# The bias of a graph layer's edge products: from a matmul of TensorE to an add of VectorE

## The chip, the cores and the metric

One core of a Trainium2 chip runs the whole program. The metric is the device time of one execution in microseconds. Of each kernel several executions are timed, and one more is taken with the hardware profiler.

## What is computed

A graph layer over 100,000 nodes of 256 features and 25,000 edges, followed by a residual and a layer norm. The edges come sorted by `dst`. Cut to what matters:

```python
t1 = feat @ W1
msg = t1[src] + feat[src] * feat[dst] @ W2
msg = msg / (sqrt(out_deg[src]) * sqrt(out_deg[dst]))[:, None]
agg = segment_sum(msg, dst)
embed = where(in_cnt[:, None] > 0, t1 + agg, 0) + b
embed = leaky_relu(embed, 0.01)
embed = embed / max(norm(embed, axis=1), 1e-12)
return layernorm(x + embed)
```

A node without an incoming edge gets `leaky_relu(b)`, normed, as its embedding: the same row for all such nodes.

## The kernel before, in words

The work has two kinds of steps, in an order written out by hand in the list `order` (lines 96 to 103). Every engine walks that list and does its own part of each step, so each engine's instructions stand in that order; semaphores make one engine wait for another.

**Dense steps** (0 to 99). All rows of `x` are treated as if they had no incoming edge. A chunk is 1,024 rows, eight to a partition; there are 98. SyncE loads a chunk into one of seven slots of `xy`. VectorE adds the constant row to it (L674, `ps_cst` in PSUM), takes the statistics (L708, L683) and the scale (L717, L697). ScalarE norms the rows (L461) and issues the store (L477). In the first dense steps a histogram of `src` is counted as well, from one-hot tiles, whose square root gives the degrees; GpSimd then looks up two degrees an edge (L399).

**Pair steps** (0 to 107). The edges are cut into 197 tiles of 127, two to a pair, so there are 99 pairs. A pair passes through the engines over ten steps; at step q the engines work on pairs q, q-1, ... as follows, and the numbers are those of the code:

- GpSimd gathers the rows of `x` at the edges' sources into `xs` (L380) and at their destinations into `xd` (L391), far ahead.
- VectorE builds `match` (L737): for each edge, the weights at the edges of the tile with the same destination.
- TensorE carries a running row from the tile before (`carried`, L856, with ScalarE's copy `carry`, L518), forms the sums over equal destinations, turned (`sums`, L867), and turns the destination rows (`turn`, L880). ScalarE copies these (L524).
- VectorE forms sum and product of the two (`combine`, L748 and L749) into `ab`.
- TensorE multiplies both by W1 and W2 (`products`, L895) into one PSUM bank of the pair, `ps_e[q]`. The bias comes first into that bank: a product of three rows of ones with the bias, split into three bf16 parts (`ones3`, `bias3`, L889).
- ScalarE copies the bank to `z` (`copy_emb`, L531), VectorE takes the leaky maximum in place (L790), ScalarE sums the squares (L541, L548), VectorE adds the normed embedding to `xd` (L809) and takes statistics (L819, L802), and ScalarE norms (`edge_norm`, L560).
- GpSimd scatters the rows of `xd` to the output (`scatter`, L410).

Twelve pair steps, 0 to 11, stand between dense steps; from pair step 12 on, only pair steps follow. These are called the dense stage and the edge stage below. GpSimd's queue is written out on its own: look-ups and early gathers first, then a wait for all dense stores, because a scatter overwrites a dense row, and then a loop over the pairs: scatter pair p, gather the sources of pair p + 28 and the destinations of pair p + 32:

```python
            for slot in range(NX):
                pool.wait_ge(s_store[slot], 16 * (-(-(STEPS - slot) // NX)))
            for p in range(PAIRS):
                scatter(p)
                if p >= 2 and is_pair(p + XLEAD):
                    gather_sources(p + XLEAD)
                if p >= 2 and is_pair(p + DLEAD):
                    gather_dests(p + DLEAD)
```

The PSUM banks of the products rotate: three for pairs 0 to 8, then a fourth, which held the constant row. `products` waits for `s_y`, the end of L809, of the pair that used the bank before.

Of the kernel before, what the change touches and what calls it, by code (L numbers as in the profile page):

```python
# [19 lines left out]
def gnn_resnorm(nc, x, src, dst, w1, w2, b, out):  # L20
# [8 lines left out]
    P = 128  # L29
# [84 lines left out]
    with ctx:  # L114
# [12 lines left out]
        ident = sb("ident", [P, P])  # L127
        w_sb = sb("w_sb", [P, 2, KB, D])
        eps = sb("eps", [P, 1])
        ones3 = sb("ones3", [3, P], BF16)  # L130
        bias3 = sb("bias3", [3, 2, D], BF16)

        cols = sb("cols", [P, 3, TILES])
        tix = sb("tix", [P, TILES, 2], I32)
# [25 lines left out]

        with ExitStack() as shared:
            iota_i = sb("iota_i", [P, LO + HC], I32, stack=shared)
            bb = sb("bb", [P, D], stack=shared)
            csq = sb("csq", [P, D], stack=shared)
            cst = sb("cst", [P, D], stack=shared)
            cn = sb("cn", [P, 4], stack=shared)
            split_f = sb("split_f", [1, 2, D], stack=shared)
            split_h = sb("split_h", [1, 3, D], BF16, stack=shared)
            rows_i = sb("rows_i", [P, 3, 2, P], I32, stack=shared)
            rows_f = sb("rows_f", [P, 3, 2, P], stack=shared)  # L170
            rows_k = sb("rows_k", [P, 2, P], stack=shared)
            cols_i = sb("cols_i", [P, 2, TILES], I32, stack=shared)
            hilo_i = sb("hilo_i", [P, 2, 2, TILES], I32, stack=shared)
            same = sb("same", [P, TILES], stack=shared)
# [40 lines left out]
        s_keys = sem("s_keys")  # L215
        s_cols = sem("s_cols")
        s_csq = sem("s_csq")
        s_split = sem("s_split")
        s_bias3 = sem("s_bias3")
        s_first = sem("s_first")  # L220
        s_rix = sem("s_rix")

# [29 lines left out]
        s_sums = sem("s_sums")  # L252
        s_ab = sem("s_ab")
        s_emb = sem("s_emb")
        s_z = sem("s_z")
        s_leaky = sem("s_leaky")
        s_sq = sem("s_sq")
# [32 lines left out]
        @block.sync  # L290
        def _(sp):
            def load(c):
                slot = c % NX
                pc, rc = parts(c)
                if c >= NX:
                    sp.wait_ge(s_store[slot], 16 * (c // NX))
                sp.dma_start(xy[0:pc, slot, 0:rc, :].rearrange("p r d -> p (r d)"),
                             x_left if pc == PL else x_chunks[c]).then_inc(s_load[slot], 16)

            def load_keys(q):  # L300
                if q >= NK:
                    sp.wait_ge(s_match, q - NK + 1)
                sp.dma_start(kr[:, q % NK, :, :].rearrange("p t e -> p (t e)"),
                             keys[bass.ds(q * 2 * P, 2 * P)].rearrange("(o e) -> o e", o=1).to_broadcast([P, 2 * P])
                             ).then_inc(s_kr[q % NK], 16)

            with nc.allow_non_contiguous_dma(reason="a few columns of indices"):
                sp.dma_start(first_ix[:, :], bass.AP(tensor=dst.tensor, offset=TE - 1, ap=[[1, P], [TE, NF]])
                             ).then_inc(s_first, 16)
            sp.dma_start(bb[:, :], b.rearrange("(o d) -> o d", o=1).to_broadcast([P, D])).then_inc(s_bias, 16)  # L310
            sp.wait_ge(s_zero, 1)
            for k, (vec, on) in enumerate(((src, 0), (dst, 0), (dst, 1))):
                def shifted_rows(first, tiles, width):
                    return bass.AP(tensor=vec.tensor, offset=first * TE - 1 + on, ap=[[TE, tiles], [1, width]])
                sp.dma_start(rows_i[0:1, k, 0, 1 - on:P],
                             vec[0:P - 1 + on].rearrange("(o e) -> o e", o=1)).then_inc(s_rows, 16)
                sp.dma_start(rows_i[1:P, k, 0, :], shifted_rows(1, TOP - 1, P)).then_inc(s_rows, 16)
                sp.dma_start(rows_i[0:REST - 2, k, 1, :], shifted_rows(TOP, REST - 2, P)).then_inc(s_rows, 16)  # L318
                sp.dma_start(rows_i[REST - 2:REST - 1, k, 1, 0:E_LAST + 1 - on],
                             shifted_rows(USED - 1, 1, E_LAST + 1 - on)).then_inc(s_rows, 16)  # L320
            for c in range(AHEAD):
                load(c)
            sp.wait_ge(s_split, 1)
            for k in range(3):
                for h in range(2):
                    sp.dma_start(bias3[k:k + 1, h, :], split_h[0:1, k, :]).then_inc(s_bias3, 16)
            sp.wait_ge(s_rows_f, 2)
            sp.dma_start(keys[0:TOP * P].rearrange("(t e) -> t e", e=P), rows_k[:, 0, :]).then_inc(s_keys, 16)
            sp.dma_start(keys[TOP * P:TILES * P].rearrange("(t e) -> t e", e=P), rows_k[0:REST, 1, :]).then_inc(s_keys, 16)

            def dense_step(c):
                if is_chunk(c + AHEAD):
                    load(c + AHEAD)

            def pair_step(q):
                if is_pair(q + NK):
                    load_keys(q + NK)

            for kind, n in order:
                if kind == "dense":  # L340
                    if n == 6:
                        sp.dma_start(w_sb[:, 0, :, :], w1.rearrange("(k p) n -> p k n", p=P)).then_inc(s_w, 16)
                        sp.dma_start(w_sb[:, 1, :, :], w2.rearrange("(k p) n -> p k n", p=P)).then_inc(s_w, 16)
                        sp.wait_ge(s_keys, 32)
                    if n == LS + 2:
                        sp.wait_ge(s_table, 32)
                        sp.wait_ge(s_hist, BATCHES)
                        for q in range(NK):
                            load_keys(q)
                    dense_step(n)  # L350
                else:
                    pair_step(n)
            for slot in range(NX):
                sp.wait_ge(s_store[slot], 16 * (-(-(STEPS - slot) // NX)))

        @block.gpsimd
        def _(pool):
            nc.gpsimd.memset(rows_i[:, 0, :, :], PAD_SRC)
            nc.gpsimd.memset(rows_i[:, 1, :, :], PAD_DST)
            nc.gpsimd.memset(rows_i[:, 2, :, :], PAD_DST + 1)  # L360
            nc.gpsimd.memset(ones3[:, :], 1.0)
            nc.gpsimd.memset(eps[:, :], LN_EPS)
            nc.gpsimd.memset(ident[:, :], 0.0).then_inc(s_zero, 1)
            pool.wait_ge(s_zero, 1)
# [55 lines left out]
                ).then_inc(s_xdin[t % 8], 16)  # L420
            pool.wait_ge(s_rix, 2)
            pool.wait_ge(s_keys, 32)
            pool.wait_ge(s_bias3, 96)
            for p in range(XP):
                gather_sources(p)
                gather_dests(p)
# [22 lines left out]
        def _(act):  # L449
# [75 lines left out]
                                     ACT.Copy).then_inc(s_xdt, 1)  # L525

            def copy_emb(q):
                act.wait_ge(s_emb, q + 1)
                if q >= NZ:
                    act.wait_ge(s_leaky, q - NZ + 1)  # L530
                nc.scalar.activation(z[:, q % NZ, :, :].rearrange("p h d -> p (h d)"), ps_e[q][:, :],  # L531
                                     ACT.Copy).then_inc(s_z, 1)
# [58 lines left out]
        def _(dve):  # L591
            done = [0]

            def setup(ins):
# [3 lines left out]

            nc.vector.memset(look[:, USED:TILES, :], 1.0)
            dve.wait_ge(s_bias, 16)  # L600
            setup(nc.vector.tensor_copy(split_h[:, 0, :], bb[0:1, :]))
            nc.vector.scalar_tensor_tensor(out=cst[:, :], in0=bb[:, :], scalar=SLOPE, in1=bb[:, :],
                                           op0=ALU.mult, op1=ALU.max).then_inc(s_leakyb, 1)
            setup(nc.vector.tensor_tensor(split_f[:, 0, :], bb[0:1, :], split_h[:, 0, :], ALU.subtract))
            setup(nc.vector.tensor_copy(split_h[:, 1, :], split_f[:, 0, :]))
            setup(nc.vector.tensor_tensor(split_f[:, 1, :], split_f[:, 0, :], split_h[:, 1, :], ALU.subtract))
            nc.vector.tensor_copy(split_h[:, 2, :], split_f[:, 1, :]).then_inc(s_split, 1)
            dve.wait_ge(s_iota, 1)
            setup(nc.vector.tensor_copy(iota_h[:, :], iota_i[:, :]))
            dve.wait_ge(s_csq, 2)  # L610
# [141 lines left out]
            def pair_step(q):  # L752
# [2 lines left out]
                weighed.update(need)  # L755
                for g in need:
                    edge_weights(g)
                if is_pair(q - 6):
                    m = q - 6
                    dve.wait_ge(s_norm, m + 1)  # L760
                    if m >= NS:
                        dve.wait_ge(s_unit, m - NS + 1)
                    nc.vector.tensor_scalar(nrc[:, m % NS, :], nrm[:, m % NS, :], 1e-12, None, ALU.max).then_inc(s_clamp, 1)  # L763
# [69 lines left out]
        def _(pe):  # L833
# [49 lines left out]
            def products(q):  # L883
# [2 lines left out]
                    pe.wait_ge(s_y, max(k for k in range(q) if ring[k] == ring[q]) + 1)  # L886
                if q == first_on_cst:
                    pe.wait_ge(s_added, STEPS)
                nc.tensor.matmul(ps_e[q][:, :], ones3[:, :], bias3[:, :, :].rearrange("p h d -> p (h d)"),  # L889
                                 start=True, stop=False)  # L890
                for h in range(2):
                    acc = ps_e[q][:, h * D:(h + 1) * D]
                    for m in range(2):
                        for k in range(KB):
                            last = nc.tensor.matmul(acc, ab[:, q % NA, m, h, k, :], w_sb[:, m, k, :],  # L895
                                                    start=False, stop=(h == 1 and m == 1 and k == KB - 1))
                last.then_inc(s_emb, 1)

            def pair_step(q):
# [11 lines left out]
                    products(q - 3)  # L911

            pe.wait_ge(s_w, 32)
            pe.wait_ge(s_bias3, 96)
            pe.wait_ge(s_clip, 1)
            for kind, n in order:
                if kind == "pair":
# [26 lines left out]
```

## Time and profile before

| | us |
|---|---|
| median of 3 runs | 1294.57 (1293.98 to 1295.43) |
| the profiled execution | 1294.23 |
| its span in the profile | 1292.4 |
| VectorE busy in the span | 1039.9 (80%) |
| GpSimd busy | 951.3 (74%) |
| ScalarE busy | 887.5 (69%) |
| TensorE busy | 760.9 (59%) |

The span runs from the first instruction to the last; 1.8 us of the execution's time lie around it. A share over the span is a mean over stages with different limits, so a stage is read by itself. An engine's idle time stands with what released it; "issue" is time in which it waited for nothing that the profile shows. A line that handles float32 matmuls shows twice as many records as instructions. GpSimd's rows are the issue of an indirect DMA; its data land later.

### The profile page before, as it was taken

To read this page: it belongs to the slowest core of one execution; us is meant where nothing else is said; L and a number is where in the kernel's file an instruction comes from. 1 tells how busy PE (TensorE), PEld (TensorE's weight loads), DVE (VectorE), ACT (ScalarE), POOL (GpSimd) and SP (SyncE) were. 2 spreads that over 40 slices of the span, in tenths; PEclk is the share of its full clock that TensorE was granted. 3 is DMA by queue.
4 is the path that set the end of the run, shared out by engine and by line. 5 is a ranking of instruction groups with operands and counts; after the bars stand their busy time and mean duration, and the time that the engine had idled before them with its cause. 6 is when DMAs were issued, how large, how long until landed. Compare 5 with 4: busy or idle time off the path is not lost.

```text
span 1292.4 us, 16662 instructions
## 1 busy us (share of the span) xinstructions
PE 760.9 (59%) x3665; PEld 512.4 (40%) x3665; DVE 1039.9 (80%) x3683; ACT 887.5 (69%) x2231; POOL 951.3 (74%) x998
## 2 busy tenths in 40 slices
PE   1967000021122322233208999999999999999991
PEld 0433000010011111121105667776666666677770
DVE  4976999999999999999995666666666666666663
ACT  2998778778777877788786555555555555555553
POOL 4777777777777777777755777777777777777775
PEclk9998555555566666666658999999999999999996
DMA  6456899999999999999973333434434334444321
GB/s 243 157 196 224 325 415 397 367 389 358 372 380 375 366 362 340 352 334 346 352 283 115 101 110 111 116 114 116 118 118 118 120 118 120 121 120 119 113 96 67
DMA packets 87052, 292.93 MB, mean 227 GB/s; under 512 B 28801, under 2 KB 43498, under 8 KB 62120
## 3 DMA queue, kind: packets, MB, share of 16 engines
q1 hardware_dynamic: 31608, 116.46, 25.7%
q10 hardware_dynamic: 14368, 102.81, 19.3%
q0 software_dynamic: 40976, 72.60, 18.6%
q8 instruction: 30, 0.49, 0.2%
q14 instruction: 70, 0.57, 0.1%
HBM read 168.18 MB, written 128.72 MB: 230 GB/s over the span
## 4 chain that ended last, share of the span: by engine, by line
DVE 42%; PE 41%; ACT 7%; DMA 3%; POOL 3%; issue 2%; SPq 1%; ACTq 0%; POOLq 0%; DVEq 0%
PE ps L895 22%; DVE bst L708 18%; DVE xy L674 16%; PE ps L867 6%; PE ps L856 6%; ACT oh_hi L488 5%; DVE mv L683 4%; DMA out_dram<-xd,six 3%; PE ps L880 3%; POOL out_dram L410 3%; ACT xy L461 2%; PE ps L889 2%; PE ps L847 1%; DVE rstd L717 1%; SPq L318 1%
## 5 line engine op out<-in xcount | busy, mean ns | idle before, releaser
L399 POOL DMA_INDIRECT look<-degree_root_table,tix x394 | 372.0, 944 | 120.1 <-issue 120.1
L461 ACT ACTIVATE xy<-xy,nmr,rstd 128x256 f32<-128x256 f32 (+1 forms) x783 | 404.4, 587 | 73.9 <-DVE nmr L697 70.4
L895 PE MATMUL ps<-w_sb,ab 128*128 128x256 f32 x1584 | 388.9, 401 | 0.0
L856 PE MATMUL ps<-xs,match 128*1 128x256 f32 x394 | 123.8, 397 | 444.9 <-ACT xs L518 286.7
L895 PEld LDWEIGHTS ps<-w_sb,ab 128*128 128x128 f32 x1584 | 307.4, 199 | 66.2 <-issue 24.5
L708 DVE BATCH_NORM_STATS2 bst<-xy 128x6 f32<-128x256 f32 (+1 forms) x783 | 267.0, 405 | 0.0
L410 POOL DMA_INDIRECT out_dram<-xd,six x197 | 197.6, 1003 | 78.4 <-issue 52.8
L380 POOL DMA_INDIRECT xs<-in_x_dram,rix x197 | 191.7, 973 | 71.2 <-issue 58.6
L674 DVE TENSOR_TENSOR xy<-xy,ps 128x2048 f32<-128x2048 f32 x98 | 223.2, 2278 | 0.0
L391 POOL DMA_INDIRECT xd<-in_x_dram,rix x185 | 175.8, 950 | 56.4 <-issue 56.4
L856 PEld LDWEIGHTS ps<-xs,match 128*1 128x1 f32 x394 | 17.3, 80 | 497.0 <-issue 496.3
L531 ACT ACTIVATE z<-ps 128x512 f32<-128x512 f32 x99 | 59.1, 597 | 188.3 <-PE ps L895 184.1
L763 DVE TENSOR_SCALAR nrc<-nrm 128x2 f32<-128x2 f32 x99 | 20.0, 202 | 140.1 <-ACT nrm L548 140.1
L867 PE MATMUL ps<-match,xs 128*128 128x128 f32 x792 | 117.3, 292 | 0.0
L518 ACT ACTIVATE xs<-ps 1x256 f32<-1x256 f32 x197 | 73.1, 371 | 64.3 <-PE ps L856 62.8
L867 PEld LDWEIGHTS ps<-match,xs 128*128 128x128 f32 x792 | 98.3, 195 | 44.2 <-issue 43.2
L748 DVE TENSOR_TENSOR ab<-ps,xdt 128x512 f32<-128x512 f32 x99 | 68.4, 691 | 50.5 <-PE ps L895 50.4
L560 ACT ACTIVATE xd<-xd,enm,ers 128x256 f32<-128x256 f32 x198 | 106.3, 584 | 0.0
L488 ACT ACTIVATE oh_hi<-iota_h,step_at 128x392 f16<-128x392 f16 x157 | 81.2, 606 | 19.4 <-DVE step_at L636 17.2
L847 PE MATMUL ps<-oh_hi,oh_lo 128*128 128x392 f16 x394 | 77.2, 355 | 26.7 <-ACT oh_hi L488 17.6
L809 DVE SCALAR_TENSOR_TENSOR xd<-ps,unit,xd 128x256 f32<-128x256 f32 x198 | 83.5, 463 | 0.0
L541 ACT ACTIVATE sq<-ps 128x256 f32<-128x256 f32 x198 | 73.5, 371 | 11.3 <-DVE ps L790 8.1
(81 smaller groups left out, 909.7 us busy)
## 6 DMA issues: line engine op xcount, KB each, us to landing
xy<-in_x_dram SPq DMA_DIRECT2D x97, 1024.0 KB, 8.6
out_dram<-xy ACTq DMA_DIRECT2D x97, 1024.0 KB, 8.3
kr<-edge_keys SPq DMA_DIRECT2D x99, 128.0 KB, 3.2
look<-degree_root_table,tix POOLq DMA_INDIRECT x394, 5.8
xs<-in_x_dram,rix POOLq DMA_INDIRECT x197, 2.9
out_dram<-xd,six POOLq DMA_INDIRECT x197, 2.4
xd<-in_x_dram,rix POOLq DMA_INDIRECT x185, 2.9
xy<-in_x_dram SPq DMA_DIRECT2D x1, 672.0 KB, 6.2
```

Source lines behind the costliest of these rows:

```text
L380: nc.gpsimd.indirect_dma_start(xs[:, t % KX, :], None, x, bass.IndirectOffsetOnAxis(ap=rix[:, t, 0:1], axis=0)).then_inc(s_xsin[t % 8], 16)
L391: nc.gpsimd.indirect_dma_start(xd[:, t % KD, :], None, x, bass.IndirectOffsetOnAxis(ap=rix[:, t, 1:2], axis=0)).then_inc(s_xdin[t % 8], 16)
L399: nc.gpsimd.indirect_dma_start(look[:, t, k:k + 1], None, table, bass.IndirectOffsetOnAxis(ap=tix[:, t, k:k + 1], axis=0)).then_inc(s_look ...
L410: nc.gpsimd.indirect_dma_start(out, bass.IndirectOffsetOnAxis(ap=six[:, t, 0:1], axis=0), xd[:, t % KD, :], None, bounds_check=last_row, o ...
L461: ins = nc.scalar.activation(xy[0:pc, slot, r, :], xy[0:pc, slot, r, :], ACT.Identity, scale=rstd[0:pc, slot, r:r + 1], bias=nmr[0:pc, slo ...
L488: last = nc.scalar.activation(oh_hi[:, k % HB, t % HT, :], iota_h[:, LO:LO + HC], ACT.Sign, bias=step_at[:, t:t + 1])
L560: ins = nc.scalar.activation(xd[:, t, :], xd[:, t, :], ACT.Identity, scale=ers[:, q % NS, h:h + 1], bias=enm[:, q % NS, h:h + 1])
L674: nc.vector.tensor_tensor(rows, rows, ps_cst[0:pc, :, :].to_broadcast([pc, rc, D]), ALU.add).then_inc(s_added, 1)
L708: ins = nc.vector.bn_stats(bst[0:pc, c % 2, r, :], xy[0:pc, slot, r, :])
L856: nc.tensor.matmul(ps_c, match[:, t // 2 % NM, t % 2, 0:1], xs[:, t % KX, :], start=True, stop=True).then_inc(s_csum, 1)
L867: last = nc.tensor.matmul(ps_s[q % 2][:, at:at + P], xs[:, t % KX, k * P:(k + 1) * P], match[:, q % NM, h, :], start=True, stop=True)
L895: last = nc.tensor.matmul(acc, ab[:, q % NA, m, h, k, :], w_sb[:, m, k, :], start=False, stop=(h == 1 and m == 1 and k == KB - 1))
```

## The change

The bias product L889, its operands `ones3` and `bias3`, the split into three parts and the six small DMAs that placed them are gone. The bias stays in SBUF on all partitions (`bb`). At the head of its part of pair step q VectorE waits for the products of pair q-4 and adds the bias to that pair's bank in place, for both tiles in one instruction. `copy_emb` on ScalarE, in the same step, waits for that add (`s_biased`) instead of for the products. The first product of each tile now starts its accumulation.

```diff
-            sp.wait_ge(s_split, 1)
-            for k in range(3):
-                for h in range(2):
-                    sp.dma_start(bias3[k:k + 1, h, :], split_h[0:1, k, :]).then_inc(s_bias3, 16)
...
-            nc.gpsimd.memset(ones3[:, :], 1.0)
...
-            pool.wait_ge(s_bias3, 96)
             for p in range(XP):
                 gather_sources(p)
...
             def copy_emb(q):
-                act.wait_ge(s_emb, q + 1)
+                act.wait_ge(s_biased, q + 1)
...
-            setup(nc.vector.tensor_copy(split_h[:, 0, :], bb[0:1, :]))
...
-            setup(nc.vector.tensor_tensor(split_f[:, 0, :], bb[0:1, :], split_h[:, 0, :], ALU.subtract))
-            setup(nc.vector.tensor_copy(split_h[:, 1, :], split_f[:, 0, :]))
-            setup(nc.vector.tensor_tensor(split_f[:, 1, :], split_f[:, 0, :], split_h[:, 1, :], ALU.subtract))
-            nc.vector.tensor_copy(split_h[:, 2, :], split_f[:, 1, :]).then_inc(s_split, 1)
...
                 for g in need:
                     edge_weights(g)
+                if is_pair(q - 4):
+                    m = q - 4
+                    dve.wait_ge(s_emb, m + 1)
+                    both = ps_e[m][:, :].rearrange("p (h d) -> p h d", h=2)
+                    nc.vector.tensor_tensor(both, both, bb[:, :, :].to_broadcast([P, 2, D]), ALU.add).then_inc(s_biased, 1)
                 if is_pair(q - 6):
...
-                nc.tensor.matmul(ps_e[q][:, :], ones3[:, :], bias3[:, :, :].rearrange("p h d -> p (h d)"),
-                                 start=True, stop=False)
...
-                                                    start=False, stop=(h == 1 and m == 1 and k == KB - 1))
+                                                    start=(m == 0 and k == 0), stop=(m == 1 and k == KB - 1))
```

In the order of VectorE's instructions, the last pair step of the dense stage (step 11) reads before:

```order
L697 SCALAR_TENSOR_TENSOR nmr<-mv,rstd 128x8
L763 TENSOR_SCALAR nrc<-nrm 128x2
L769 RECIPROCAL ers<-esd 128x2
L737 TENSOR_SCALAR match<-kr,cols,weight 128x128 x2
L781 RECIPROCAL unit<-nrc 128x2
L785 SCALAR_TENSOR_TENSOR enm<-emv,ers 128x2
L790 SCALAR_TENSOR_TENSOR ps<-ps,z 128x512
L748 TENSOR_TENSOR ab<-ps,xdt 128x512
```

and with the change, whose lines have other numbers:

```order
L681 SCALAR_TENSOR_TENSOR nmr<-mv,rstd 128x8
L746 TENSOR_TENSOR ps<-ps,bb 128x512
L752 TENSOR_SCALAR nrc<-nrm 128x2
L758 RECIPROCAL ers<-esd 128x2
L721 TENSOR_SCALAR match<-kr,cols,weight 128x128 x2
L770 RECIPROCAL unit<-nrc 128x2
L774 SCALAR_TENSOR_TENSOR enm<-emv,ers 128x2
L779 SCALAR_TENSOR_TENSOR ps<-ps,z 128x512
L732 TENSOR_TENSOR ab<-ps,xdt 128x512
```

The add L746 stands ahead of the clamp, the match and the leaky maximum of the step. Eight of the 99 adds stand before the last dense step on VectorE.

## Rows read from the trace of the kernel before

**Rows 1.** Stretch, length, busy of PE, PEld, DVE, ACT, POOL; clock, DMA share.

```profile
225.00:640.00 415.00, 100.85 (x351) 63.97 (x351) 412.99 (x1427) 327.76 (x713) 313.58 (x333) 0.58 0.96 361
692.00:1250.00 558.00, 558.00 (x2816) 390.84 (x2816) 379.93 (x1335) 327.79 (x1025) 425.63 (x435) 1.00 0.38 114
```

**Rows 2.** Timeline, TensorE in a steady step: start us, us, engine, line, what.

```profile
999.80 0.38 PE L889 MATMUL ps<-bias,ones 3*128 3x512 bf16 x1
...
1005.82 0.59 PE L856 MATMUL ps<-xs,match 128*1 128x256 f32 x2
...
1006.34 0.39 PE L889 MATMUL ps<-bias,ones 3*128 3x512 bf16 x1
...
1006.66 3.72 PE L895 MATMUL ps<-w_sb,ab 128*128 128x256 f32 x16
```

**Rows 3.** Groups by line, GpSimd, 686 to 1283 us: busy, mean ns | idle before.

```profile
L410 POOL DMA_INDIRECT out_dram<-xd,six x197 | 197.6, 1003 | 78.4 <-issue 52.8 <-ACT xd L560 21.3 <-DMA out_dram<-xd,six 4.3
L380 POOL DMA_INDIRECT xs<-in_x_dram,rix x137 | 134.5, 981 | 41.8 <-issue 40.6 <-PE ps L867 0.9 <-DMA out_dram<-xd,six 0.3
L391 POOL DMA_INDIRECT xd<-in_x_dram,rix x129 | 122.2, 947 | 39.3 <-issue 39.3
```

**Rows 4.** Timeline, GpSimd: its first scatter, the one that waited, the last.

```profile
686.50 1.02 POOL L410 DMA_INDIRECT out_dram<-xd,six  x1 [18.15 <-ACT xd L560]
...
1270.84 0.98 POOL L410 DMA_INDIRECT out_dram<-xd,six  x1 [0.76 <-ACT xd L560]
...
1281.15 0.98 POOL L410 DMA_INDIRECT out_dram<-xd,six  x1 [0.30 <-issue]
```

**Rows 5.** Timeline, the end of the dense stage.

```profile
676.39 0.16 DVE L697 SCALAR_TENSOR_TENSOR nmr<-mv,rstd 96x7 f32<-96x7 f32 x1
...
678.01 3.55 ACT L461 ACTIVATE xy<-xy,nmr,rstd 96x256 f32<-96x256 f32 x7 [0.42 <-ACT xy L461]
...
681.59 0.34 ACTq L477 DMA_DIRECT2D out_dram<-xy  x1
```

**Rows 6.** Timeline, VectorE in a pair's step of the dense stage.

```profile
584.16 0.69 DVE L790 SCALAR_TENSOR_TENSOR ps<-ps,z 128x512 f32<-128x512 f32 x1
584.76 0.68 DVE L748 TENSOR_TENSOR ab<-ps,xdt 128x512 f32<-128x512 f32 x1
```

**Rows 7.** VectorE's waits from 225 to 640 us: total us, times, longest.

```profile
DVE rstd L717 <- ACT std L470: 1.9, 1, 1.9
```

**Rows 8.** Timeline, VectorE and ScalarE in a steady step.

```profile
1003.88 0.60 ACT L531 ACTIVATE z<-ps 128x512 f32<-128x512 f32 x1 [2.04 <-PE ps L895]
...
1003.97 0.69 DVE L748 TENSOR_TENSOR ab<-ps,xdt 128x512 f32<-128x512 f32 x1 [0.55 <-PE ps L895]
...
1004.40 0.37 ACT L518 ACTIVATE xs<-ps 1x256 f32<-1x256 f32 x1
```

**Rows 9.** Timeline and DMA issues, slack of scatters and gathers.

```profile
693.39 1.07 ACT L560 ACTIVATE xd<-xd,enm,ers 128x256 f32<-128x256 f32 x2
...
707.07 1.02 POOL L410 DMA_INDIRECT out_dram<-xd,six  x1 [0.30 <-issue]
...
1195.47 0.97 POOL L380 DMA_INDIRECT xs<-in_x_dram,rix  x1 [0.30 <-issue]
...
1226.05 0.59 PE L856 MATMUL ps<-xs,match 128*1 128x256 f32 x2
...
xs<-in_x_dram,rix POOLq DMA_INDIRECT x197, 2.9
```

**Rows 10.** Timeline, the start, around the six small DMAs of the bias.

```profile
15.85 4.01 SPq L326 DMA_DIRECT2D bias<-split_h  x6
...
19.15 0.56 DVE L616 CAST rows_f<-rows_i 128x768 f32<-128x768 int32 x1 [9.79 <-DMA rows_i<-in_dst_dram]
...
30.39 0.95 POOL L380 DMA_INDIRECT xs<-in_x_dram,rix  x1 [11.44 <-DMA edge_keys<-rows_k]
```

**Rows 11.** The page, groups by line: the look-ups, nearly all in the dense stage.

```profile
L399 POOL DMA_INDIRECT look<-degree_root_table,tix x394 | 372.0, 944 | 120.1 <-issue 120.1
```

More of the change, by code:

```diff
@@ L129, in gnn_resnorm @@
         eps = sb("eps", [P, 1])
-        ones3 = sb("ones3", [3, P], BF16)
-        bias3 = sb("bias3", [3, 2, D], BF16)
+        bb = sb("bb", [P, 1, D])
         cols = sb("cols", [P, 3, TILES])
@@ L162, in gnn_resnorm @@
             iota_i = sb("iota_i", [P, LO + HC], I32, stack=shared)
-            bb = sb("bb", [P, D], stack=shared)
             csq = sb("csq", [P, D], stack=shared)
@@ L166, in gnn_resnorm @@
             cn = sb("cn", [P, 4], stack=shared)
-            split_f = sb("split_f", [1, 2, D], stack=shared)
-            split_h = sb("split_h", [1, 3, D], BF16, stack=shared)
             rows_i = sb("rows_i", [P, 3, 2, P], I32, stack=shared)
@@ L217, in gnn_resnorm @@
         s_csq = sem("s_csq")
-        s_split = sem("s_split")
-        s_bias3 = sem("s_bias3")
         s_first = sem("s_first")
@@ L254, in gnn_resnorm @@
         s_emb = sem("s_emb")
+        s_biased = sem("s_biased")
         s_z = sem("s_z")
@@ L309, in _ @@
                              ).then_inc(s_first, 16)
-            sp.dma_start(bb[:, :], b.rearrange("(o d) -> o d", o=1).to_broadcast([P, D])).then_inc(s_bias, 16)
+            sp.dma_start(bb[:, 0, :], b.rearrange("(o d) -> o d", o=1).to_broadcast([P, D])).then_inc(s_bias, 16)
             sp.wait_ge(s_zero, 1)
@@ L600, in _ @@
             dve.wait_ge(s_bias, 16)
-            setup(nc.vector.tensor_copy(split_h[:, 0, :], bb[0:1, :]))
-            nc.vector.scalar_tensor_tensor(out=cst[:, :], in0=bb[:, :], scalar=SLOPE, in1=bb[:, :],
+            nc.vector.scalar_tensor_tensor(out=cst[:, :], in0=bb[:, 0, :], scalar=SLOPE, in1=bb[:, 0, :],
                                            op0=ALU.mult, op1=ALU.max).then_inc(s_leakyb, 1)
-            setup(nc.vector.tensor_tensor(split_f[:, 0, :], bb[0:1, :], split_h[:, 0, :], ALU.subtract))
-            setup(nc.vector.tensor_copy(split_h[:, 1, :], split_f[:, 0, :]))
-            setup(nc.vector.tensor_tensor(split_f[:, 1, :], split_f[:, 0, :], split_h[:, 1, :], ALU.subtract))
-            nc.vector.tensor_copy(split_h[:, 2, :], split_f[:, 1, :]).then_inc(s_split, 1)
             dve.wait_ge(s_iota, 1)
@@ L913, in _ @@
             pe.wait_ge(s_w, 32)
-            pe.wait_ge(s_bias3, 96)
             pe.wait_ge(s_clip, 1)
```

## The prediction, made before the changed kernel ran

> **What bounds the kernel now.** I read four views: busy time by stretch, the timeline of a steady step, GpSimd's groups, and GpSimd's timeline.
>
> The stretches show two stages with different limits. From 225 to 640 us, the dense stage, VectorE is busy for 412.99 of 415.00 us. From 692 to 1250 us, the edge stage, TensorE is busy for all 558.00 us and GpSimd for 425.63, which is 76% [rows 1]. That looks like a TensorE bound, and the timeline of a step agrees: the bias product L889 starts at 999.80 and again at 1006.34, so a pair takes 6.54 us of TensorE, with no idle time before any matmul [rows 2].
>
> But a share of busy time leaves out the gap between two DMAs on GpSimd. From 686 to 1283 us GpSimd issues 197 scatters, 137 source gathers and 129 destination gathers: 463 DMAs, 454.3 us busy and 159.5 us idle [rows 3]. One wait of 18.15 us stands before the first scatter. The rest, 141.4 us over 462 gaps, is 0.31 us each, and nearly all of it is put down to "issue", to nothing that the profile shows [rows 3, 4]. So GpSimd runs one unbroken chain, about 1.29 us a DMA: 454.3 + 141.4 = 595.7 us, and from the first scatter at 686.50 to the end of the last one at 1282.13 it is 595.6 us [rows 4]. In all of it one gap is longer than its neighbours: 0.76 us before the scatter at 1270.84, where it waited for ScalarE's edge norm, so 0.46 us more than 0.30 [rows 4]. The span ends 10.3 us after GpSimd's last DMA.
>
> So two chains run side by side in the edge stage and arrive within half a microsecond of each other: TensorE's, with VectorE and ScalarE behind it, and GpSimd's. While GpSimd gathers, a pair takes six DMAs, 7.7 us of it against TensorE's 6.54. Towards the end only two scatters a pair are left, and it catches up.
>
> What starts GpSimd's chain is the end of the dense stage. Its first scatter waits until all dense rows are stored. VectorE's last step at 676.39 lets ScalarE norm the last rows from 678.01. The last store is issued at 681.59, and the scatters begin at 686.50 [rows 4, 5].
>
> **The change part by part.**
>
> *The bias product leaves TensorE.* From L889's start to that of the first product behind it are 0.32 us [rows 2]. Pairs 9 to 98 come after the dense stage, so at most 90 x 0.32 = 28.8 us leave TensorE's chain. I cost this at 0.46 us, not 28.8: only the one longer gap goes, because GpSimd's 463 DMAs are untouched. The earlier products lie in the dense stage, where TensorE waits anyway.
>
> The Trainium skill, "Perfetto Trace Analysis", section Optimization Strategies, says the aim is in general to keep the matmul engine as highly utilised as possible. By that rule the shorter list of an engine that is never idle is the gain, and the sum would be that of rival A. The trace has a second engine without a free gap, which the rule doesn't ask about.
>
> *The add comes to VectorE.* It stands first in a pair's step. There are 99, one for each pair; the one for pair q-4 is in step q. The dense stage holds steps 0 to 11, so eight of them, for pairs 0 to 7, fall where VectorE is the limit. Each pushes back the end of that stage, and with it the first scatter. The nearest row is an instruction of the same size, 128x512 f32 with one operand in PSUM and one in SBUF: L790 starts at 584.16 and the next at 584.76, 0.60 us apart, each 0.68 to 0.69 long [rows 6]. I take 0.60, since the neighbours overlap by the rest: 8 x 0.60 = 4.8 us. The bounds: 8 x 0.69 = 5.5 us if nothing overlapped, and 0 if VectorE's time there were hidden. It is not, as far as the rows go: from 225 to 640 us VectorE waited once, for 1.9 us, and never for a load [rows 7].
>
> The Trainium skill, "VectorE: DVE Perf Modes", section "The TRN2 errata", gives an fp32 add of N elements (N + 151) / 0.96 ns, so 691 ns here, and the length of the rows agrees. Charged in full it would put the sum 0.7 us higher. But the rows also show the next instruction starting 0.09 us before that length is over, and a queue that is never empty pays the distance between starts, so I stay with 0.60.
>
> *The other 91 adds* fall in the edge stage. VectorE was busy there for 379.93 of 558.00 us [rows 1], 4.45 us of each 6.54. With 0.69 more it is 5.1 of at least 6.2, so it still fits.
>
> *The new wait.* VectorE now waits at the head of its step for the products of pair q-4. Before, it did so only at L748, at 1003.97, after the match, the clamp and L790 [rows 8]. All these are now queued behind the add, some 2 us later in the step. ScalarE's copy L531, at 1003.88 just after the products, now waits for the add: 1003.97 + 0.69 = 1004.66, and the carry L518, which starts 0.52 after it, moves from 1004.40 to about 1005.2 and ends by 1005.6. TensorE needs that carry for L856 at 1005.82 [rows 2, 8]. The slack is some 0.2 us, so I cost the wait at nothing. If it is used up, TensorE loses part of the 0.32, which GpSimd's chain still covers.
>
> *Scatters and gathers.* Pair 4's edge norm ends at 694.46 and its scatter is issued at 707.07: 12.6 us of slack for the 2 us or so that the step grows in latency, and a pair of GpSimd is longer than one of TensorE. The tightest gather is late: pair 95's second one, issued at 1195.47, lands 2.9 us later, and TensorE begins that pair at 1226.05, about 27 us behind [rows 9]. TensorE may come up to 86 x 0.32 = 27.5 us earlier, so it may just meet its gathers. Then it waits for GpSimd, which costs nothing more.
>
> *The start.* Six small DMAs and four small VectorE instructions go, with a GpSimd memset. SyncE issued those DMAs from 15.85 to 19.86, while the index rows that VectorE needs came at 19.15. VectorE stood idle for 9.79 us before that, and GpSimd's first source gather waited 11.44 us for the edge keys [rows 10]. I cost this at 0.
>
> **Sum:** 4.8 - 0.46 = 4.3 us. The profiled execution took 1294.23 us (span 1292.4), so 1298.6. The median of the three runs is 1294.57, 0.34 above the profiled one, well inside what follows. About 0.2%, 2.6 us, is what a measurement can tell from no change here.
>
> **The rivals.**
>
> A, *TensorE's gain comes through.* This ends on the other side, faster: 1294.2 + 4.8 - 28.8 = 1270. For it: TensorE is never idle in the edge stage. Against: 595.6 us of GpSimd without a gap, which start later and hold as many DMAs. It would need GpSimd's 0.30 us gaps to be a hidden wait for TensorE's chain. They have the same length everywhere. 5%.
>
> B, *the adds in the dense stage are hidden*, because the DMA engines (96% busy there [rows 1]) or ScalarE set its pace: about 1294, no change. For it: that DMA share. Against: VectorE never waited for a load. 13%.
>
> C, *the carry comes late.* ScalarE's copy held behind the add delays L518, TensorE stands at L856 in every pair, and its chain overtakes GpSimd's. Both tie now, so this decides once the stall is more than the 0.32 us saved. With the whole add exposed it is 0.69 - 0.32 = 0.37 us a pair, 33 us over 90 pairs: up to 1332. Against: the 0.2 us of slack. 5%.
>
> D, *the adds slow GpSimd's DMAs.* 91 x 0.6 = 55 us at the worst. Against: the look-ups of the dense stage, beside a VectorE that is 99.5% busy, take 944 ns, and the gathers of the edge stage 947 [rows 3, 11]. 2%.
>
> **How the numbers follow.** The forecast has 75%, with its own range of 1297 to 1300.5. The range reaches down to B and up past the longest price of the adds: 1293.8 to 1301.5. Faster by over 0.2% is A: 5%. Within 0.2% is B and the low edge of the forecast, should the adds overlap more: 20%. Slower is the rest of the forecast with C and D: 75%.
>
> **What would show it.** The first scatter at about 691.3 instead of 686.50. GpSimd from there without a gap over 0.3 us, for about 595 us, with 463 DMAs. The new line on VectorE, 99 times near 0.69 us. TensorE idle in the edge stage, its last product some 20 us earlier. Wrong would be: a first scatter at 686.5 (B), a last one well before 1280 (A), or GpSimd waiting for edge norms (C).

## The result and the profile after

The changed kernel takes 1299.66 us, median of 7 runs (1298.62 to 1300.16), against 1294.94 for the kernel before in the same runs (1293.98 to 1295.59). The ratio is 1.0034, 95% interval 1.0023 to 1.0046: slower, by 3.0 to 6.0 us. The profiled execution takes 1298.62 us, its span is 1296.8, 4.4 more than before. In this kernel the add is L746, the products are L882, the scatter L400, the source gather L370, the destination gather L381.

GpSimd from its first scatter on, by groups (busy, mean ns | idle before), answers to [rows 3]:

```profile
L400 POOL DMA_INDIRECT out_dram<-xd,six x197 | 198.4, 1007 | 81.2 <-issue 51.2 <-ACT xd L549 22.7 <-DMA out_dram<-xd,six 7.3
L370 POOL DMA_INDIRECT xs<-in_x_dram,rix x137 | 134.8, 984 | 41.7 <-issue 39.3 <-PE ps L856 1.8 <-DMA out_dram<-xd,six 0.6
L381 POOL DMA_INDIRECT xd<-in_x_dram,rix x129 | 122.4, 949 | 39.3 <-issue 39.3
```

Its first and last scatter, from the timeline, answer to [rows 4]:

```profile
690.19 1.02 POOL L400 DMA_INDIRECT out_dram<-xd,six  x1 [21.49 <-ACT xd L549]
...
1285.53 0.99 POOL L400 DMA_INDIRECT out_dram<-xd,six  x1 [0.30 <-issue]
```

The same 463 DMAs, still without a free gap, begin 3.7 us later and end 4.4 us later: 1286.52 against 1282.13. From the first scatter to the end of the last they take 596.3 us, before 595.6. No gap longer than the usual 0.30 is left; the one of 0.76 us near the end is gone. Busy time grew by 1.3 us over the 463, about 3 ns a DMA. The span again ends 10.3 us behind the last one.

TensorE in a steady step, from the timeline, answers to [rows 2]:

```profile
1000.88 0.59 PE L845 MATMUL ps<-xs,match 128*1 128x256 f32 x2
...
1002.93 0.59 PE L845 MATMUL ps<-xs,match 128*1 128x256 f32 x2
...
1003.45 3.72 PE L882 MATMUL ps<-w_sb,ab 128*128 128x256 f32 x16
...
1007.10 0.59 PE L845 MATMUL ps<-xs,match 128*1 128x256 f32 x2
...
1238.68 3.69 PE L882 MATMUL ps<-w_sb,ab 128*128 128x256 f32 x16 [0.47 <-DVE xd L798]
```

The products follow 0.52 us behind the second carry, where the bias stood before. A step lasts 1007.10 - 1000.88 = 6.22 us instead of 6.54. The last product, the row at 1238.68, ends at 1242.4. In the kernel before, the last one reads

```profile
1260.83 3.72 PE L895 MATMUL ps<-w_sb,ab 128*128 128x256 f32 x16
```

and ends at 1264.55, so TensorE is now done 22 us earlier. What is ready early then waits for GpSimd's scatters.

By stretch, answering to [rows 1] (length; busy us of PE, PEld, DVE, ACT, POOL; clock, DMA share, GB/s):

```profile
225.00:640.00 415.00, 95.14 (x342) 62.55 (x342) 412.99 (x1418) 323.35 (x704) 313.97 (x332) 0.59 0.96 359
692.00:1250.00 558.00, 546.30 (x2808) 395.70 (x2807) 437.25 (x1493) 349.93 (x1075) 426.05 (x434) 1.00 0.38 114
```

VectorE is as full in the dense stage as before, to the hundredth. What doesn't fit any more comes later. An add there, from the timeline, answers to [rows 6]:

```profile
585.89 0.69 DVE L746 TENSOR_TENSOR ps<-ps,bb 128x512 f32<-128x512 f32 x1
586.49 0.16 DVE L752 TENSOR_SCALAR nrc<-nrm 128x2 f32<-128x2 f32 x1
```

The add is 0.69 us long, and the next instruction starts 0.60 after it. The same two chunks of the dense stage in both kernels (chunks 5 and 97; there is no add ahead of the first), the kernel before first:

```profile
127.81 2.27 DVE L674 TENSOR_TENSOR xy<-xy,ps 128x2048 f32<-128x2048 f32 x1
...
668.36 2.01 DVE L674 TENSOR_TENSOR xy<-xy,ps 96x1792 f32<-96x1792 f32 x1
```

and the changed one:

```profile
126.94 2.28 DVE L658 TENSOR_TENSOR xy<-xy,ps 128x2048 f32<-128x2048 f32 x1
...
672.10 2.01 DVE L658 TENSOR_TENSOR xy<-xy,ps 96x1792 f32<-96x1792 f32 x1
```

Between them lie 540.55 us before and 545.16 now: 4.6 us for eight adds. This distance hardly scatters. Of the ten kernels profiled (this one, the one before, and the eight below), the six without an add in the dense stage took 540.53 to 540.93 us for it, the four with the eight adds 545.05 to 545.16. At chunk 5 the changed kernel is 0.87 us ahead. That is the scatter of single executions as far as can be told: over the ten profiles chunk 5 begins anywhere from 126.86 to 129.43 us, earliest in a kernel that kept the whole start of the kernel before (`edge_nobias`). So in this profile 4.6 - 0.9 = 3.7 us reach GpSimd's first scatter.

### The profile page after: what moved, and what is told of

Read it like the earlier page. It is cut to its first block, busy times and chain, and to the rows that moved or that the text cites. A ratio compares the mean times of both kernels' runs of the same rounds, so it can differ in the third digit from the quotient of the medians.

```text
span 1296.8 us, 16551 instructions
## 1 busy us (share of the span) xinstructions
PE 724.3 (56%) x3566; PEld 502.1 (39%) x3566; DVE 1082.4 (83%) x3777; ACT 894.4 (69%) x2231; POOL 954.3 (74%) x997
## 4 chain that ended last, share of the span: by engine, by line
DVE 42%; PE 38%; ACT 8%; DMA 5%; POOL 2%; issue 2%; SPq 1%; ACTq 0%; POOLq 0%; DVEq 0%
PE ps L882 22%; DVE bst L692 18%; DVE xy L658 16%; PE ps L856 6%; PE ps L845 6%; ACT oh_hi L477 5%; DMA out_dram<-xd,six 5%; DVE mv L667 4%; PE ps L869 3%; ACT xy L450 2%; POOL out_dram L400 1%; PE ps L836 1%; DVE rstd L701 1%; SPq L313 1%; POOL xs L370 1%
## 5 line engine op out<-in xcount | busy, mean ns | idle before, releaser
L882 PE MATMUL ps<-w_sb,ab 128*128 128x256 f32 x1584 | 386.6, 399 | 13.0 <-DVE xd L798 13.0
L882 PEld LDWEIGHTS ps<-w_sb,ab 128*128 128x128 f32 x1584 | 306.5, 199 | 100.7 <-issue 54.1
L400 POOL DMA_INDIRECT out_dram<-xd,six x197 | 198.4, 1007 | 81.2 <-issue 51.2
L370 POOL DMA_INDIRECT xs<-in_x_dram,rix x197 | 192.9, 979 | 69.7 <-issue 57.3
L381 POOL DMA_INDIRECT xd<-in_x_dram,rix x185 | 175.9, 951 | 56.4 <-issue 56.4
L746 DVE TENSOR_TENSOR ps<-ps,bb 128x512 f32<-128x512 f32 x99 | 69.1, 698 | 125.9 <-PE ps L882 125.9
L798 DVE SCALAR_TENSOR_TENSOR xd<-ps,unit,xd 128x256 f32<-128x256 f32 x198 | 83.3, 460 | 0.0
L507 ACT ACTIVATE xs<-ps 1x256 f32<-1x256 f32 x197 | 70.6, 358 | 11.2 <-PE ps L845 9.6
L808 DVE BATCH_NORM_STATS2 est<-xd 128x6 f32<-128x256 f32 x198 | 73.1, 410 | 0.0
```

Source lines behind the costliest of these rows:

```text
L370: nc.gpsimd.indirect_dma_start(xs[:, t % KX, :], None, x, bass.IndirectOffsetOnAxis(ap=rix[:, t, 0:1], axis=0)).then_inc(s_xsin[t % 8], 16)
L381: nc.gpsimd.indirect_dma_start(xd[:, t % KD, :], None, x, bass.IndirectOffsetOnAxis(ap=rix[:, t, 1:2], axis=0)).then_inc(s_xdin[t % 8], 16)
L400: nc.gpsimd.indirect_dma_start(out, bass.IndirectOffsetOnAxis(ap=six[:, t, 0:1], axis=0), xd[:, t % KD, :], None, bounds_check=last_row, o ...
```

## The experiments

Three theories were on the table. **G**: GpSimd's DMA chain bounds the edge stage, and the loss is the eight adds of the dense stage, which delay its start. **T**: TensorE's chain bounds the edge stage, so its shorter list should pay. **E**: the 91 adds of the edge stage and the waits they bring cost the time. All ratios are to the kernel before, run beside each experiment. The text ahead of each time is what was expected before that run.

### Which adds cost the time

`split_dense_pe` keeps the bias product for pairs 0 to 7 and uses the add for the others; `split_dense_dve` is its mirror. The first one's edit, as against the kernel before:

```diff
+        def on_dve(q):
+            return q >= pairs_in - 4
+
+        def on_pe(q):
+            return q < pairs_in - 4
...
-                act.wait_ge(s_emb, q + 1)
+                if on_dve(q):
+                    act.wait_ge(s_biased, sum(1 for m in range(q + 1) if on_dve(m)))
+                else:
+                    act.wait_ge(s_emb, q + 1)
...
+                if is_pair(q - 4) and on_dve(q - 4):
...
+                    nc.vector.tensor_tensor(both, both, bb[:, :, :].to_broadcast([P, 2, D]), ALU.add).then_inc(s_biased, 1)
...
+                if on_pe(q):
...
-                                                    start=False, stop=(h == 1 and m == 1 and k == KB - 1))
+                                                    start=(not on_pe(q) and m == 0 and k == 0),
+                                                    stop=(m == 1 and k == KB - 1 and (h == 1 or not on_pe(q))))
```

> The eight pairs of the dense stage (0 to 7) keep their bias product on TensorE; the other 91 have the add on VectorE. Theory G (GpSimd's DMA chain bounds the edge stage, and the loss is the eight adds that delay its start): the first scatter back at about 686.5 us, the chain still 596 us, 1294.5 us, no change against the kernel before. Rival E (the 91 adds of the edge stage and their waits cost the time): stays at about 1299. Rival T (TensorE's chain bounds the edge stage): about 1268.

Measured: 1294.69 us, ratio 1.0000 (0.9991 to 1.0009). First and last scatter of its timeline:

```profile
686.80 1.02 POOL L417 DMA_INDIRECT out_dram<-xd,six  x1 [18.82 <-ACT xd L570]
...
1281.29 0.99 POOL L417 DMA_INDIRECT out_dram<-xd,six  x1 [0.30 <-issue]
```

The chain begins and ends where it did in the kernel before [rows 4], with 91 of the 99 adds in place.

> The mirror: the eight pairs of the dense stage have the add on VectorE, the other 91 keep the bias product on TensorE. Theory G: the first scatter at about 690.5 us as in the changed kernel, and TensorE's chain as late as GpSimd's again, with a wait of some 0.5 us for an edge norm: 1299.5 us. Rival E: about 1294.5, since the edge stage is that of before.

Measured: 1298.93 us, ratio 1.0032 (1.0020 to 1.0044). Its timeline, with TensorE's last product:

```profile
692.59 1.02 POOL L417 DMA_INDIRECT out_dram<-xd,six  x1 [23.36 <-ACT xd L570]
...
1287.59 0.98 POOL L417 DMA_INDIRECT out_dram<-xd,six  x1 [0.30 <-issue]
...
1266.74 3.72 PE L911 MATMUL ps<-w_sb,ab 128*128 128x256 f32 x16
```

Eight adds bring the whole loss back. The profiled execution took 1300.76 us: its chunk 5 already began 2.4 us later than in the changed kernel's profile, and its first scatter came as much later. The expected wait of 0.5 us is not in this profile. Its chain ends at 1288.57, 18.1 us behind TensorE's last product, where the kernel before had 17.6, so the edge norms were ready in time. These two settle it against E: the loss goes with the eight adds of the dense stage alone.

### Whether TensorE's saving is worth anything by itself

`edge_nobias` leaves the bias out of pairs 8 to 98: neither product nor add. Its edit is that of the split with `on_dve` always false.

> The kernel before without any bias on pairs 8 to 98: no product of TensorE and no add of VectorE; pairs 0 to 7 keep the product. Theory G: TensorE's chain is 29 us shorter and worth only the 0.5 us of the wait that goes: 1294.2 us. Rival T: about 1266.

Measured: 1294.66 us, ratio 0.9998 (0.9989 to 1.0007). TensorE's last 44 records and GpSimd's last scatter, from its timeline:

```profile
1224.69 9.66 PE L911 MATMUL ps<-w_sb,ab 128*128 128x256 f32 x44
...
1280.18 0.98 POOL L417 DMA_INDIRECT out_dram<-xd,six  x1 [0.30 <-issue]
```

TensorE ends at 1234.35, 30 us earlier than in the kernel before, and the time stays. That is against T, with no add in the kernel at all.

### Whether GpSimd's chain is the bound, in both kernels

Two edits shorten that chain, each made in both kernels. The first moves four source gathers ahead of the first scatter, into idle time of GpSimd (lead 30):

```diff
-    XLEAD, DLEAD = 28, DP - 2
+    XLEAD, DLEAD = 30, DP - 2
...
+            while more < XLEAD + 2:
+                gather_sources(more)
+                more += 1
             assert more == XLEAD + 2
```

> The changed kernel, with the sources of two more pairs (four DMAs) gathered in GpSimd's idle time ahead of its first scatter; the lead of the source gathers is 30 pairs instead of 28. Theory G: GpSimd's chain is four DMAs of 1.29 us shorter and TensorE's chain has room, so 5.2 us less than the changed kernel: 1294.5 us. Rival T: no change, about 1299.7.

Measured: 1294.09 us, ratio 0.9997 (0.9988 to 1.0006), where the changed kernel had 1.0034 (1.0023 to 1.0046). Its timeline:

```profile
690.55 1.02 POOL L400 DMA_INDIRECT out_dram<-xd,six  x1 [18.48 <-ACT xd L552]
...
1279.83 0.98 POOL L400 DMA_INDIRECT out_dram<-xd,six  x1 [0.30 <-issue]
```

The chain starts as late as with the change alone and is 590.3 us long, 6 us shorter than the 596.3; 5.2 were expected.

> The same lead of 30 in the kernel before. Theory G with the tie of the two chains: GpSimd's chain is 5.2 us shorter, but TensorE's is as long as it was, so GpSimd waits for edge norms near the end and at most some 0.5 us is gained: 1294.4 us. If GpSimd's chain alone bounded the kernel before, with room behind it: 1289.8.

Measured: 1293.96 us, ratio 0.9994 (0.9985 to 1.0003). Nothing that this measurement can tell is gained, and the timeline of GpSimd shows why. These are its five longest gaps near the end:

```profile
1256.88 0.98 POOL L410 DMA_INDIRECT out_dram<-xd,six  x1 [0.73 <-ACT xd L563]
...
1261.74 0.98 POOL L410 DMA_INDIRECT out_dram<-xd,six  x1 [2.59 <-ACT xd L563]
...
1265.48 0.98 POOL L410 DMA_INDIRECT out_dram<-xd,six  x1 [1.47 <-ACT xd L563]
...
1269.45 0.98 POOL L410 DMA_INDIRECT out_dram<-xd,six  x1 [1.70 <-ACT xd L563]
...
1272.80 0.98 POOL L410 DMA_INDIRECT out_dram<-xd,six  x1 [1.08 <-ACT xd L563]
```

Over the usual 0.30 each, they are 6.1 us of waiting for edge norms, behind TensorE's chain: about what the four DMAs saved. The same edit is worth 5 us in one kernel and nothing clear in the other, because the change has given TensorE room that GpSimd's chain can use.

The second edit takes far more off GpSimd: 24 source gathers become plain loads from SyncE.

```diff
+                p = q + 14
+                if by_sp(2 * p):
+                    sp.wait_ge(s_sums, p - XP + 1)
+                    for t in (2 * p, 2 * p + 1):
+                        sp.wait_ge(*sources_in(t - 8))
+                        sp.dma_start(xs[:, t % KX, :], x[t * P:(t + 1) * P, :]).then_inc(s_xsp[t % 8], 16)
```

> The kernel before with 24 of GpSimd's source gathers (pairs 60 to 71) replaced by plain loads of other rows from SyncE's queue, so the messages of these pairs are of the wrong sources. GpSimd's chain is 24 x 1.29 = 31 us shorter. Theory G with the tie: TensorE's chain holds the end where it was, at most 0.5 us gained: 1294.4 us. If TensorE had room: down to 1264.

Measured: 1295.03 us, ratio 0.9999 (0.9990 to 1.0009). GpSimd's waits for edge norms from 1200 us on, in its profile (us in total, times, longest):

```profile
POOL out_dram L427 <- ACT xd L577: 34.4, 12, 4.3
```

Over the usual 0.30 each, that is 30.8 us: all that the 24 gathers saved comes back as waits. TensorE's last products:

```profile
1262.82 3.72 PE L912 MATMUL ps<-w_sb,ab 128*128 128x256 f32 x16
```

> The changed kernel with the same 24 gathers replaced by plain loads of other rows. Theory G: GpSimd's chain alone would end 31 us earlier, but TensorE's chain, whose last product ended at 1242.4 us, now sets the end: some 20 to 26 us less than the changed kernel, about 1276. That is TensorE's saving of 0.32 us a pair come through. Rival E (the adds and waits hold the edge stage back): 1299 or little less.

Measured: 1275.79 us, ratio 0.9857 (0.9842 to 0.9872), 24 us less than the changed kernel. Its timeline, with one of the five waits that now stand near the end:

```profile
1239.86 3.69 PE L899 MATMUL ps<-w_sb,ab 128*128 128x256 f32 x16 [0.60 <-DVE xd L815]
...
1240.54 0.98 POOL L417 DMA_INDIRECT out_dram<-xd,six  x1 [2.02 <-ACT xd L566]
...
1261.37 0.99 POOL L417 DMA_INDIRECT out_dram<-xd,six  x1 [0.30 <-issue]
```

Here TensorE's saving comes through: its last products start 23 us earlier than in `before_fewer`, and GpSimd waits for TensorE's chain again, by 5.4 us in all. With fewer DMAs on GpSimd the change is worth 1275.79 - 1295.03 = -19 us, where on the kernel as it stands it costs 4.7. The adds of the edge stage hold TensorE back little: its only waits from 690 to 1250 us are three, 4.2 us together, for banks that an earlier pair still held.

### A version faster than both

The experiments point to one: the product where TensorE has time and VectorE has none (pairs 0 to 7), the add elsewhere, and a shorter chain of GpSimd. `split_xp21` is the split with one more pair of source buffers, a lead of 31 and the loop of the lead of 30, which gathers the extra pairs ahead of the first scatter:

```diff
-    XP, DP = 20, 34
+    XP, DP = 21, 34
...
-    XLEAD, DLEAD = 28, DP - 2
+    XLEAD, DLEAD = 31, DP - 2
```

> The split (bias products on TensorE for pairs 0 to 7, adds on VectorE for the others) with room for one more pair of sources (21 instead of 20) and a lead of 31, so that six source gathers leave the chain behind the first scatter. Theory G: 6 x 1.29 = 7.7 us less than the split alone, 1286.8 us, faster than both kernels. Rival T or E: no gain over the split.

Measured: 1287.10 us, ratio 0.9937 (0.9923 to 0.9951).

```profile
687.23 1.02 POOL L417 DMA_INDIRECT out_dram<-xd,six  x1 [11.54 <-ACT xd L573]
...
1274.04 0.98 POOL L417 DMA_INDIRECT out_dram<-xd,six  x1 [0.30 <-issue]
...
1238.20 3.69 PE L914 MATMUL ps<-w_sb,ab 128*128 128x256 f32 x16 [0.47 <-DVE xd L827]
```

131 source gathers are left behind the first scatter instead of 137, and the chain from 687.23 to 1275.02 is 587.8 us. It is still the bound: TensorE ends 33 us before it, and 11.54 us of GpSimd's time ahead of the first scatter are still idle.

## Why the prediction was right

**The bound.** Right, and shown. GpSimd's chain set the end before and after, tied with TensorE's before. A TensorE list 30 us shorter alone moved nothing (`edge_nobias`), and 24 DMAs (31 us) fewer on GpSimd alone moved nothing (`before_fewer`). With both (`after_fewer`) the time was 19 us below that of the kernel before and 24 below that of the changed kernel.

**The eight adds: 4.8 us.** They measured 4.6 us between two chunks that enclose them, and each add's 0.60 us from start to start was as read from the nearest row. The bound of 0.69 us each would have been too high. The split and its mirror show that these eight carry the loss.

**The start: 0.** Not shown wrong. The profiled run was 0.9 us ahead at chunk 5, so its first scatter came at 690.19 and not at 691.3. That lies inside the 2.6 us by which chunk 5 scatters over the ten profiles, and the medians, 4.7 us apart, show no gain beside the 4.6 us of the adds. No run tried the start alone.

**The gap that goes: 0.46 us.** It went, but no gain from it is shown: the chain took 596.3 us against 595.6 with the gap, and in the four kernels that ran all 463 DMAs without such a gap it took 595.4 to 596.3. The term is smaller than this scatter. The sum of 4.3 us met 4.4 us in the profiled executions and 4.7 in the medians. That the profiles agree to 0.1 us is luck: the start came out 0.9 us better than costed and the chain 1.2 us worse.

**The new waits: 0.** Right. Three rows of a steady step, VectorE and ScalarE, answer to [rows 8]:

```profile
1000.99 0.70 DVE L746 TENSOR_TENSOR ps<-ps,bb 128x512 f32<-128x512 f32 x1 [1.39 <-PE ps L882]
...
1001.72 0.60 ACT L520 ACTIVATE z<-ps 128x512 f32<-128x512 f32 x1 [1.39 <-DVE ps L746]
1002.22 0.36 ACT L507 ACTIVATE xs<-ps 1x256 f32<-1x256 f32 x1
```

The carry L507 ends at 1002.58 and TensorE needs it at 1002.93: 0.35 us of slack, where I had reckoned 0.2. What the profile now books as waits is large and costs nothing. From 700 to 1250 us (us in total, times, longest):

```profile
ACT z L520 <- DVE ps L746: 122.6, 88, 3.2
DVE ps L746 <- PE ps L882: 118.6, 86, 3.2
ACT sq L530 <- DVE ps L779: 49.1, 90, 1.1
...
PE ps L882 <- DVE xd L798: 2.3, 2, 1.8
```

Only the last of these stands on TensorE: products that waited for their PSUM bank, since L798 of the pair that held it now comes later. The view begins at 700 us and leaves out one more, before the product at 696.79. In all there are three in the edge stage, 4.1 us: 1.8 each for pairs 10 and 11, whose bank was that of the pair three before, and 0.5 for the last pair. The kernel before has none in the edge stage; in the dense stage both have six. I had not counted them, and with the later start of the edge stage they are why TensorE ends 22 us earlier and not 28.8; its room covers them. No product waited for a gather.

**Rivals.** A (TensorE's gain comes through) is excluded by the profile after and by `edge_nobias`, C (the carry comes late) by the slack above. B (the adds of the dense stage are hidden) is excluded by the two splits. D (the adds slow GpSimd's DMAs) has 1.3 us of busy time in the one profile for it, of 55 us at the worst. `split_dense_pe`, with 91 of the adds, shows 1004 ns a scatter against 1003 before, and `split_dense_dve`, with none of those 91, shows 1006, so D is not shown.

**One sign was wrong.** I had TensorE idle in the edge stage. Apart from the three waits it isn't: from 1000 to 1200 us it is busy all the time in the changed kernel too (the row has the columns of [rows 1]).

```profile
1000.00:1200.00 200.00, 200.00 (x1030) 144.12 (x1029) 156.23 (x534) 125.56 (x386) 152.53 (x156) 1.00 0.40 120
```

It runs ahead of GpSimd's scatters, since sources lie ready far ahead, and what it gains is idle time behind its last product.

## What to carry to other kernels

Before work is taken off an engine that is busy all the time, ask which chain sets the end: here an engine at 76% busy time ran a queue with next to no free time, because the 0.30 us between two of its DMAs are not counted as busy. When two chains tie, shortening one shows nothing, so measure each with the other shortened as well. Work that moves between engines should go by stage: the same add was free in 91 places and cost 0.6 us in each of the eight where its new engine was full.

## What the runs showed of the hardware

GpSimd's pace in the edge stage, about 1.29 us from one indirect DMA to the next, hardly moved with anything that the other engines did in these kernels. The mean of a scatter is 1003 to 1007 ns in all ten kernels profiled, and the chain of 463 DMAs took 595.4 to 596.3 us from the first start to the last end in the five kernels that kept all of them; only the kernel before has a longer gap in it, of 0.46 us more than the rest.

On VectorE in the dense stage, where it has next to no idle time, an add of 128x512 f32 with one operand in PSUM cost about its distance to the next start, and not its length: the adds of the dense stage are 0.68 to 0.69 us long, the next instruction starts 0.60 to 0.61 behind each, and eight of them cost 4.6 us.
